# Wide-and-deep scoring kernel: order of the first unit's split work, and the width of the logit product

### What does this kernel compute?

```python
emb = emb_tables[table_ids, cat_features]                 # 26 tables, 2048 samples, 64 values each
x = concatenate([numerical_features, emb_flat], axis=1)   # 13 + 26*64 values a sample
linear_out = relu(x @ w_wide + b_wide)                    # one number a sample
h = x
for w, b in ((w0, b0), (w1, b1), (w2, b2), (w3, b3)):     # widths 1024, 1024, 512, 256
    h = relu(h @ w + b)
dnn_out = h @ w4 + b4
return sigmoid(dnn_out + linear_out)
```

### Which lines change?

In unit 0 both split lists (ScalarE's and VectorE's) are reordered. The split of unit 1's first row group and of its numerical features (`start_unit(1)`) moves from ahead of weight tile 20 to behind tile 24, that is behind the evacuation of the second layer. The split of unit 1's second row group moves from ahead of the evacuation of the third layer to behind that of the fourth: on ScalarE behind the casts of unit 1's weight tiles 1 to 3, on VectorE ahead of the addition that gives the logit and signals `logits_read`. Later units keep their order. The logit product takes as many columns as the next unit has (320, 448, 512, 512 where it took 256, 320, 448, 512), and GpSimd zeroes `wide_hl` at the start.

```diff
--- before.py
+++ after.py
@@ -285,6 +285,7 @@
         def _(pool):
             pool.memset(raw(ones[:]), 1.0).then_inc(const_set, 1)
             pool.memset(raw(num_w[:]), 0.0)
+            pool.memset(raw(wide_hl[:]), 0.0)
             pool.memset(raw(num_x[:]), 0.0).then_inc(const_set, 1)
 
             def gather(u, n, n_next):
@@ -406,18 +407,22 @@
                 split_w(u, 2 * Q + 1)
                 act.wait_ge(wide_added, ADDS * (u + 1))
                 fold(u, n, 2 * u, wide[P // 2:, 0:n])
-                for kt in range(2 * Q + 2, ST2 - 1):
+                turn = STREAM - 2 if u == 0 else ST2 - 1
+                for kt in range(2 * Q + 2, turn):
                     split_w(u, kt)
-                if n_next:
+                if n_next and u > 0:
                     start_unit(u + 1, n_next)
-                for kt in range(ST2 - 1, STREAM - 2):
+                for kt in range(turn, STREAM - 2):
                     split_w(u, kt)
                 evacuate(u, n, 1)
                 for kt in range(STREAM - 2, STREAM):
                     split_w(u, kt)
+                if u == 0:
+                    start_unit(1, n_next)
                 if n_next:
                     split_w(u + 1, 0)
-                    split_x(u + 1, n_next, 1)
+                    if u > 0:
+                        split_x(u + 1, n_next, 1)
                 if not n_next:
                     relu_wide(u, n)
                     act.wait_ge(wide_relu, u + 1)
@@ -430,6 +435,8 @@
                     fold(u, n, 2 * u + 1, h_f[P // 2:, 0, 0:n])
                     for kt in range(1, WS):
                         split_w(u + 1, kt)
+                    if u == 0:
+                        split_x(1, n_next, 1)
                     act.wait_ge(logits_read, u + 1)
                     sums = logit[:, 0:n]
                 else:
@@ -617,18 +624,16 @@
                     split_w(2 * Q + 1)
                 fold(n, 2 * u, wide[0:P // 2, 0:n], wide_split)
                 if first:
-                    for kt in range(2 * Q + 2, ST2 - 1):
+                    for kt in range(2 * Q + 2, STREAM - 2):
                         split_w(kt)
-                if n_next:
+                elif n_next:
                     start_unit(u + 1, n_next)
-                if first:
-                    for kt in range(ST2 - 1, STREAM - 2):
-                        split_w(kt)
                 evacuate(u, n, 1)
                 if first:
                     for kt in range(STREAM - 2, STREAM):
                         split_w(kt)
-                if n_next:
+                    start_unit(1, n_next)
+                elif n_next:
                     split_x(u + 1, n_next, 1)
                 if not n_next:
                     dve.wait_ge(linear_hi, 1)
@@ -636,6 +641,8 @@
                 evacuate(u, n, 2)
                 if n_next:
                     evacuate(u, n, 3)
+                    if first:
+                        split_x(1, n_next, 1)
                     dve.wait_ge(wide_relu, u + 1)
                     dve.wait_ge(logits_done, u + 1)
                     nc.vector.tensor_tensor(logit[:, 0:n], home(u, LOGIT)[0:1, 0:n], relu_w[:, 0:n], ALU.add).then_inc(logits_read, 1)
@@ -799,8 +806,7 @@
                     input_tile(u, n, 0, fifth(u))
                     wait_relu(pe, u - 1, TILES - 1)
                     pe.wait_ge(terms_split, u)
-                    n0 = UNITS[u - 1]
-                    nc.tensor.matmul(home(u - 1, LOGIT)[0:1, 0:n0], ones[:], wide_hl[:, 0:n0], start=True, stop=True).then_inc(logits_done, 1)
+                    nc.tensor.matmul(home(u - 1, LOGIT)[0:1, 0:n], ones[:], wide_hl[:, 0:n], start=True, stop=True).then_inc(logits_done, 1)
                     pe.wait_ge(x_split, KT0 * u + 2)
                     wait_w(u, 1)
                     input_tile(u, n, 1, early(u) + fifth(u))
```

### What does the profiler show before the change?

One profiled execution on the slowest core, in us unless ns is written; L12 is line 12 of the kernel. 1 busy time (PEld: TensorE's weight loads), 2 busy tenths in 40 slices (PEclk: granted clock), 3 DMA queues, 4 the chain that ended last, 5 costly groups with the idle time before them and its releaser, 6 DMA issues.

```text
span 634.2 us, 8824 instructions
## 1 busy us (share of the span) xinstructions
PE 593.3 (94%) x3175; PEld 528.3 (83%) x3175; DVE 264.0 (42%) x616; ACT 260.2 (41%) x404; POOL 403.2 (64%) x423
## 2 busy tenths in 40 slices
PE   0098998999999999999999999999999999999998
PEld 0097998999999999899998888888888888888885
DVE  6547769544335442253155342342344344030223
ACT  5256546534536432172335232352435333151323
POOL 6777777777777777777777777777777774000000
PEclk9999999999999999999999999999999999999999
DMA  7749599899999588777775677767675676555500
GB/s 246 267 144 350 163 402 342 319 319 338 350 309 325 181 271 245 232 243 248 251 226 158 209 224 209 234 216 220 219 210 158 191 211 227 188 192 191 196 34 0
DMA packets 83141, 146.81 MB, mean 232 GB/s; under 512 B 14677, under 2 KB 15464, under 8 KB 83098
## 3 DMA queue, kind: packets, MB, share of 16 engines
q1 hardware_dynamic: 69632, 132.56, 61.3%
q0 software_dynamic: 13312, 13.66, 10.0%
q10 hardware_dynamic: 154, 0.04, 0.0%
HBM read 133.08 MB, written 13.12 MB: 231 GB/s over the span
## 4 chain that ended last, share of the span: by engine, by line
PE 58%; POOL 30%; issue 9%; DMA 2%; DVE 0%; ACT 0%; DVEq 0%
POOL rows L299 30%; PE bank L684 14%; PE bank L683 14%; PE bank L682 14%; PE bank L732 8%; PE bank L723 4%; DMA rows<-emb,idx 2%; PE bank L699 1%; PE bank L700 1%; PE bank L705 1%; PE bank L743 1%; DMA par<-params 0%; PE bank L703 0%; PE bank L786 0%; DVE turned L519 0%
## 5 line engine op out<-in xcount | busy, mean ns | idle before, releaser
L299 POOL DMA_INDIRECT rows<-emb,idx x416 | 401.6, 965 | 128.2 <-issue 125.9
L313 ACT CAST w_h<-w_in 128x1024 fp32r<-128x1024 f32 x125 | 129.4, 1049 | 184.2 <-DMA w_in<-w 86.6
L682 PE MATMUL bank<-even_h,w_h 128*128 128x512 f32 (+3 forms) x310 | 108.0, 348 | 1.9 <-DVE w_l L488 1.8
L683 PE MATMUL bank<-even_l,w_h 128*128 128x512 f32 (+3 forms) x310 | 107.6, 347 | 0.0
L684 PE MATMUL bank<-even_h,w_l 128*128 128x512 f32 (+3 forms) x310 | 107.6, 347 | 0.0
L682 PE MATMUL bank<-x_h,w_h 128*128 128x512 f32 (+3 forms) x280 | 97.7, 349 | 0.1
L683 PE MATMUL bank<-x_l,w_h 128*128 128x512 f32 (+3 forms) x280 | 97.5, 348 | 0.0
L684 PE MATMUL bank<-x_h,w_l 128*128 128x512 f32 (+3 forms) x280 | 97.4, 348 | 0.0
L732 PE MATMUL bank<-x_h,w_h 128*128 128x512 f32 (+3 forms) x240 | 83.2, 351 | 4.4 <-ACT x_h L330 4.4
L732 PE MATMUL bank<-x_h,w_l 128*128 128x512 f32 (+3 forms) x240 | 82.8, 349 | 0.0
L523 DVE TENSOR_TENSOR x_l<-turned,x_h 128x256 fp32r<-128x256 f32 (+3 forms) x120 | 37.4, 370 | 89.9 <-ACT x_h L330 88.2
(11 more groups left out here) (90 smaller groups left out, 722.6 us busy)
## 6 DMA issues: line engine op xcount, KB each, us to landing
w_l<-lo_kept SPq DMA_DIRECT2D x200, 256.0 KB, 3.4
w_in<-w0e SPq DMA_DIRECT2D x130, 256.0 KB, 5.1
w_in<-w SPq DMA_DIRECT2D x120, 256.0 KB, 4.5
lo_kept<-w_l SPq DMA_DIRECT2D x25, 512.0 KB, 6.9
rows<-emb,idx POOLq DMA_INDIRECT x416, 4.1
h_f<-w SPq DMA_DIRECT2D x1, 512.0 KB, 6.0
h_f<-w0n SPq DMA_DIRECT2D x1, 320.0 KB, 3.6
num_in<-num_t SPq DMA_DIRECT2D x2, 96.0 KB, 3.9
```

The costliest lines, as they stand in the source:

```text
L299: pool.indirect_dma_start(rows[q][:, c, :], None, emb, bass.IndirectOffsetOnAxis(ap=idx[:, at:at + 1], axis=0)).then_inc(rows_here[q], 16)
L313: nc.scalar.copy(w_h[:, s, :], w_in[:, s, :]).then_inc(w_hi, 1)
L682: nc.tensor.matmul(dst, wh[:, cols], xh, start=False, stop=False, skip_group_check=shared)
L683: nc.tensor.matmul(dst, wh[:, cols], xl, start=False, stop=False, skip_group_check=shared)
```

### How long did it take before?

| what | value |
|---|---|
| time, median of 3 runs | 637.26 us (636.81 to 638.21) |
| time of the profiled execution | 635.95 us |
| its span in the profile | 634.2 us |
| TensorE matmul busy | 593.3 us, 94% |
| TensorE weight load busy | 528.3 us, 83% |
| VectorE busy | 264.0 us, 42% |
| ScalarE busy | 260.2 us, 41% |
| GpSimd busy | 403.2 us, 64% |
| mean granted TensorE clock | 0.997 |

### What was predicted before the run?

TensorE was taken to bound the kernel where the change acts. 637.26 + 2.5 (new wait) + 0.1 (wider products) - 0.3 (wait removed), perhaps 0.3 more given back, gave 639.3 us, between 637.4 and 640.6.

### Did it help?

The kernel needs nearly the same time, 0.31% more.

| | before | after |
|---|---|---|
| time, median | 637.3 us (21 runs, 635.79 to 639.11) | 639.59 us (21 runs, 636.64 to 641.27) |
| ratio to before, 95% interval | | 1.0031 (1.0021 to 1.0041) |
| time of the profiled execution | 635.95 us | 639.90 us |
| its span | 634.2 us | 638.1 us |
| TensorE matmul busy | 593.3 us | 596.3 us |

The kernel became 0.31% slower by the ratio, 2.3 us by the medians.

What follows compares the result with a forecast made beforehand.

Steps and rivals of the forecast that it cites:

- The sum for the new wait: TensorE's last two output tiles of unit 1 wait for the logit's addition, ending 127.3, with hand-overs 127.5: about 2.5 us.
- The wait taken away: TensorE's 1.79 us wait at the second layer's last weight tile goes; the gain at the end is 0 to 0.3 us.
- The wider products: Logit products over more columns: about 0.1 us cost in all, the extra memset nothing.
- what is given back: Where a later unit waits for its rows, perhaps 0.3 us of the loss returns.
- The prediction's sum: Whole kernel: 637.26 + 2.5 + 0.1 - 0.3, perhaps 0.3 more given back: 639.3 us.
- The other side: Tile 22 lands earlier, whole 1.79 us kept: 638.0 or 636.5 us; chances within 0.2% 0.17, faster by over 0.2% 0.06.
- an overlap: VectorE's operations on the second row group run while TensorE is busy with its six tiles: 636.5 instead of 638.0 us.

### Why was the prediction right?

**Main cause.** The kernel is slower because VectorE now splits unit 1's second row group ahead of the addition that gives unit 0's logit. TensorE's last two output tiles of unit 1 wait for that addition: a new wait of 2.03 us, their start 2.38 us later (127.33 us after, 124.95 before). With VectorE's part of that move undone alone the kernel took 637.76 us, ratio 0.9994 (0.9978 to 1.0010) to the kernel before. With that move made alone, on both engines, it took 638.99 us, ratio 1.0031 (1.0012 to 1.0050), which is the changed kernel's own 1.0031. One shows that the loss goes without it, the other that it needs nothing else.

**The sum for the new wait** (three casts end near 124.03, 2.83 us for the group, 0.41 for the addition, so 127.3, with hand-overs 127.5): the addition ended at 126.87 + 0.41 = 127.28 us. The step held because each term was a duration of the same operation on the same shape elsewhere in the trace, and because the casts began only 0.2 us later than before. The prediction named 2.5 us; the trace has 2.03 us as a wait and 2.38 us as the later start.

**The wait taken away is worth almost nothing.** At the second layer's last weight tile, tile 20, TensorE had waited 1.79 us for the tile's low part. The prediction gave the end of this wait a worth of 0 to 0.3 us, since tile 22's DMA and not the rows let the evacuation begin, and its sum took 0.3. The wait turned into waits of 1.21 and 0.53 us at the next layer's first tile, and VectorE began to evacuate at 101.93 us (before 101.83). All six traces bear this out. From ScalarE's cast of tile 22 to unit 0's logit product passed 22.5 us in each of the three with the first row group behind tile 24; in two with the old order it was 22.6 us, and 22.9 in the third, where the granted clock was 0.50 from 99 to 102 us. So the new order gains about 0.1 us there, whether TensorE waited at tile 20 or not. That tile 22 holds the evacuation back is read from the traces; no run put the evacuation ahead of it.

**The wider products** were forecast to cost 0.1 us, with no row behind it. Alone they gave a ratio of 1.0000 (0.9984 to 1.0015). With the products narrow again the changed kernel had 1.0038 (1.0019 to 1.0058), with the wide ones 1.0031. Neither run shows an effect of the width.

**The term that was mis-sized is what is given back.** The prediction allowed 0.3 us "where a later unit waits for its rows". The trace before has a wait of 0.71 us there, at 263 us. It vanished entirely, and the distance between the two traces fell by 0.87 us at it. With the new wait taken out, TensorE waited 2.42 us at that place. So in the kernel before it had 0.7 to 0.9 us of slack up to 263 us: what it loses earlier costs what is left beyond this slack, and what it gains earlier buys little, as it then waits for the gathers. The page before has this in the chain that ended last, 30% of which is GpSimd's gathers. In the traces GpSimd is busy 0.94 us with a gather and begins the next after 1.25 us, both as medians, in all six kernels alike. The Trainium skill, "DMA: Bandwidth & Descriptors", section "SWDGE vs HWDGE vs iDMA", says that descriptors of DMAs issued from GpSimd are computed in software on one of its cores; this fits the busy time of a gather, though no run here shows what GpSimd does in it.

**What the mechanism is worth.** The prediction's sum came to 2.0 us. The changed kernel with narrow products, traced at the same pace of matmuls as the kernel before, was 2.10 us late behind the new wait and 1.3 us late from 263 us on. In the changed kernel itself, 2.50 us at unit 1's logit product less the 0.87 given back leave 1.6. The medians give 2.3 us (by the interval 1.3 to 2.6), and 1.7 and 1.6 us for the two other kernels that have the wait. That 639.3 us came so close to 639.59 is in part luck.

**The other side** (tile 22 lands earlier, so that the gain is kept and the time is 638.0 or 636.5 us) did not come about: the tile's cast began at 99.51 us, before at 99.21. Over the six traces it began between 98.55 and 99.21 us in the old order and between 98.59 and 99.51 in the new, so no effect of the change is seen in it. Even then the gathers would have taken back most of the gain, which the prediction did not see. Its 636.5 us took 1.5 us more off for an overlap, without a row that gives this size.

**What it did not have, the pace.** The two profiled spans differ by 3.9 us, and 2.3 us of this come from the unit of 448 columns, whose matmuls were 206.7 ns apart against 202.7: 0.9 us ahead of the place at 263 us and 1.4 behind it. This is no effect of the change that could be shown. Of the six traces the slower distance covers that unit in the changed kernel, in the old order with wide products and in the old order with the second group moved, where the products are narrow. With the second group behind the addition it begins only at 269 us, where the granted clock came back from 0.50, and the kernel before and the changed kernel with narrow products do not have it. Neither the width nor the order sorts them. The wide products alone stayed at a ratio of 1.0000 with an upper bound of 1.0015, 1.0 us, below the 1.4 us that the slower distance costs behind 263 us. So it belongs, as far as these traces show, to the spread between executions of one kernel, 3.3 us before and 4.6 us after, and what sets it stays open. A single pair of traces would have overstated the loss.

**What it did not have, the clock.** In four of the six traces the granted clock was 0.50 in one short stretch (from 62 to 64 us in the kernel before), the level of 1.2 GHz and not of 2.4, and the mean over the span was 0.997. The trace with two such stretches has 0.995, the one with none 1.000. In the kernels with the new wait 15 of 45 executions had a mean of 0.995, in those without it 2 of the 59 whose clock is on record. The executions at 0.995 took 639.6 us on average against 639.2 for the others in the changed kernel, 640.4 against 638.6 with its products narrow, and 640.4 against 638.3 with the second group alone moved. So a part of the loss in the medians seems to come by way of the clock. How much, and whether the second fall stands behind the new wait, no trace shows.

### What carries over to other kernels?

Taking away a wait of the bounding engine pays only if the next thing that the engine needs comes earlier too. Before taking one away, look for the DMA, cast or evacuation behind it that will not move, and for the later place where another engine's chain catches up. When work is moved in an in-order list, ask what small result now stands behind it: here 0.41 us of addition, on which TensorE's last two output tiles hang, ended up behind 3.3 us of splitting and a wait for another engine's casts. Such a loss is best forecast as a finish time, from durations of the same operations on the same shapes, and set against the time at which it is needed.

### What did the runs show of the hardware?

Matmuls with 448 moving columns, each with its own weight load, ran at one of two steady distances, 202.7 or 206.7 ns, at a granted clock of 1.00 (the level of 2.4 GHz) in either case. Ahead of unit 1's logit product all six traces had 202 to 203 ns on this unit's first tiles. In five the later distance was settled from that product on, at 216 to 219 us. In one it changed later: it was still 203 ns when TensorE began again behind its wait at 264.12 us, 373 ns while the granted clock was 0.50 (266 to 269 us), and 207 ns from 269 us on, when the clock was back. From 225 to 255 us that kernel, which splits the second row group behind the addition (first line), and the changed kernel (second line) differ:

```profile
225.00:255.00 30.00, 30.00 (x150) 1.00 0.86 271
```

```profile
225.00:255.00 30.00, 30.00 (x147) 1.00 0.84 254
```

In the units with 512 columns all six traces had 226.6 to 226.8 ns. The Trainium skill, "TensorE: Matmul & The Clock Gate", section "Back-to-back issue gap", gives the gap of a warm matmul by itself as N / 2.4 + 2.5 ns, which is 189.2 ns at 448 columns and 215.8 at 512 (an estimate by that page), and says that the spacing in a stream is set by the weight load as well, with about 131 ns as what it settles at for 512 columns. The traces lie 10.9 to 17.5 ns above the formula and far above the 131 ns, so here the measured distance decides.

A wait of TensorE was sometimes followed by a fall of the granted clock. From 266 to 269 us, right behind the wait of 2.42 us that ended at 264.12, and in another kernel from 99 to 102 us, right behind a wait of 1.85 us that ended at 98.84, it was 0.50. Behind the wait of 1.79 us that ended at 99.28 in the kernel before, and behind one of 1.97 us that ended at 264.68 in the kernel with wide products alone, it stayed at 1.00.
